# An attention and feed-forward kernel: the last unit's rounds in orders of their own, and GpSimd scaling the last chunk's other heads

**Profile.** One profiled execution on the slowest core, in us unless ns is written; L12 is line 12 of the kernel. 1 busy time (PEld: TensorE's weight loads), 2 busy tenths in 40 slices (PEclk: granted clock), 3 DMA queues, 4 the chain that ended last, 5 costly groups with the idle time before them and its releaser, 6 DMA issues. The chain is left out here.

```text
span 798.8 us, 14559 instructions
## 1 busy us (share of the span) xinstructions
PE 782.0 (98%) x5232; PEld 480.3 (60%) x5232; DVE 568.7 (71%) x1021; ACT 496.7 (62%) x686; POOL 411.7 (52%) x472
## 2 busy tenths in 40 slices
PE   8999999999989999999999999999999999999997
PEld 4678788888756555555555555555555555555545
DVE  5876546446567877777777777777878777777747
ACT  4576466463633767666677775777766667766582
POOL 3978679574651453421666434175553326736233
PEclk9999999999999999999999999999999999999999
DMA  9263444353531222333223544333344333444322
GB/s 319 80 198 106 156 160 137 128 132 131 198 96 54 63 72 54 108 93 121 86 72 119 163 150 122 96 108 117 109 112 145 100 97 100 133 133 148 117 84 73
DMA packets 61247, 95.71 MB, mean 120 GB/s; under 512 B 10552, under 2 KB 27640, under 8 KB 61176
## 3 DMA queue, kind: packets, MB, share of 16 engines
q1 hardware_dynamic: 59176, 92.42, 37.4%
q10 hardware_dynamic: 2000, 2.36, 0.9%
HBM read 57.54 MB, written 36.95 MB: 118 GB/s over the span
## 5 line engine op out<-in xcount | busy, mean ns | idle before, releaser
L1624 ACT ACTIVATE probs<-ps 128x1024 f32<-128x1024 f32 (+1 forms) x320 | 291.9, 938 | 93.0 <-PE ps L1476 91.4
L1741 DVE TENSOR_REDUCE mx<-ps 128x4 f32<-128x1024 f32 (+1 forms) x192 | 216.4, 1134 | 60.7 <-PE ps L1453 36.0
L1334 POOL TENSOR_SCALAR_AFFINE_SELECT probs<-probs 128x256 f32<-128x256 f32 (+1 forms) x192 | 93.0, 488 | 252.3 <-ACT probs L1624 251.9
L1736 DVE CUSTOM_DVE_ANT_0 ps<-ps,tri 128x512 f32<-128x512 f32 (+1 forms) x256 | 153.8, 652 | 49.1 <-PE ps L1453 49.1
L1498 PE MATMUL ps<-probs,v_ones 128*32 128x512 f32 (+3 forms) x1584 | 157.1, 486 | 0.5 <-POOL probs L1334 0.3
L1476 PE MATMUL ps<-q_s,k_s 64*128 64x512 f32 (+3 forms) x768 | 144.0, 400 | 2.7 <-DVE mx L1741 1.4
L1453 PE MATMUL ps<-k_s,q_s 48*128 48x512 f32 (+3 forms) x768 | 133.5, 379 | 2.8 <-DVE mx L1736 1.5
L1476 PEld LDWEIGHTS ps<-q_s,k_s 64*128 64x128 f32 x768 | 67.3, 185 | 101.6 <-issue 57.1
L431 PE MATMUL ps<-xh,wug_hi 128*128 128x512 f32 x256 | 106.5, 416 | 1.6 <-DVE rot L986 1.0
L486 POOL TENSOR_TENSOR a_sb<-a_sb,u_sb 128x512 f32<-128x512 f32 x64 | 82.5, 1299 | 42.6 <-DVE a_sb L472 21.0
L1453 PEld LDWEIGHTS ps<-k_s,q_s 48*128 48x128 f32 x768 | 68.8, 185 | 58.6 <-ACT probs L1624 38.6
(11 more groups left out here) (151 smaller groups left out, 1055.8 us busy)
## 6 DMA issues: line engine op xcount, KB each, us to landing
scr_qk<-kinds SPq DMA_DIRECT2D x64, 256.0 KB, 2.4
q_s<-scr_qk SPq DMA_DIRECT2D x64, 128.0 KB, 2.8
k_s<-scr_qk SPq DMA_DIRECT2D x64, 128.0 KB, 2.9
scr_heads<-o_raw SPq DMA_DIRECT2D x30, 256.0 KB, 2.1
scr_v<-v_st SPq DMA_DIRECT2D x16, 256.0 KB, 2.9
q_s<-scr_qk SPq DMA_DIRECT2D x64, 64.0 KB, 2.9
k_s<-scr_qk SPq DMA_DIRECT2D x64, 64.0 KB, 3.0
v_raw<-scr_v SPq DMA_DIRECT2D x16, 256.0 KB, 2.8
```

Of the source, the lines that this page charges most:

```text
L1334: pool.affine_select(out=part, in_=part, compare_op=ALU.is_ge, fill=0.0, base=0, pattern=pattern, channel_multiplier=-1).then_inc(cut, 1)
L1624: act.activation(probs[:, n % 2, p, :, 0:w], ps[:, bank:bank + 2, 0:w], ACT.Exp, scale=SCALE).then_inc(exp_ok, 1)
L1736: last = dve.tensor_tensor_reduce(part_of, part_of, sh.tri[:, CH - w:CH], 1.0, LOWEST, ALU.add, ALU.max, mx[:, v % 2, kind, h, i % TPC:i % ...
L1741: last = dve.tensor_reduce(out[:, :, pairs[0]:pairs[0] + n], ps[:, banks[0]:banks[0] + 2, 0:n * w].rearrange('p e (x k) -> p e x k', x=n), ...
```

**Old kernel.**

- time, median of 3: 798.6 us
- profiled execution, its own time: 800.55 us
- its span: 798.8 us
- TensorE busy: 782.0 us (98%)
- VectorE busy: 568.7 us (71%)
- ScalarE busy: 496.7 us (62%)
- GpSimd busy: 411.7 us (52%)

**Computes.**

```python
x = L0_attn_X                       # (4, 1024, 256) float32
xn = layernorm(x)
# attention: 16 heads of 16, rotary on q and k, causal softmax
s = softmax(causal(rope(xn @ Wq.T) @ rope(xn @ Wk.T).T * 16 ** -0.5)) @ (xn @ Wv.T) @ Wo.T
# feed-forward: Hadamard-rotated weights, 1024 hidden features
g = silu(ffn(xn))
return x + s * g
```

**Patch.** The last five rounds get an order each; in the last round and behind it VectorE, ScalarE and GpSimd follow lists written out by hand. For chunk 7 the scaling of the other heads and their high part go from VectorE to GpSimd, and their projection is made over the whole 512 columns (`Y0`, `Y1`) rather than in two halves. SyncE stores the heads of the unit before ahead of chunk 6's broadcast load. `MASKED` is empty, so what depends on it is as before.

```diff
-ORDER_END = 'S0 S1 V0 R H S2 S3 J0 J1 J2 J3 V1'
+ORDER_END = (
+    'S0 J1 J2 S1 H V0 R S2 J0 S3 V1 J3',
+    'J3 S0 S1 V0 S2 J2 J0 S3 J1 V1',
+    'S0 S1 D0 S2 V0 S3 V1',
+    'S0 S1 V0 S2 V1 S3',
+    'S0 P0 S1 V0 P1 S2 S3 V1 E0 D1 V2 E1 D2 Y0 F0 Y1 F1 G0 G1',
+)
...
+        elif kind == 'D':
+            new.append(('divide', min(LAST - 1 + int(k), LAST), int(k)))
+        elif kind in 'PY':
+            new.append(('piece', LAST if kind == 'Y' else LAST - 1, int(k)))
+        elif kind in 'EFG':
+            new.append(('end piece', 'EFG'.index(kind), int(k)))
...
                 if z == END:
+                    store_heads(NU - 2, 1)
                     spread_inverse(LAST - 1)
-                    store_heads(NU - 2, 1)
...
         def _(pool):
...
+            def high_part(ch):
+                pool.wait_ge(scaled, ch + 1)
+                pool.wait_ge(high, ch)
...
+                for rows, o in parts_of(ch):
+                    last = pool.tensor_copy(high_of(ch)[rows, o], heads_of(ch)[rows, o])
+                last.then_inc(high, 1)
...
-            for z in range(NROUND):
+            for z in range(END + 2):
...
-            for o in range(DC):
-                add_x(LAST - 1, o)
-            pool.wait_ge(fin_high, 2)
-            pool.wait_ge(divided, 2)
...
-            for o in range(DC):
-                add_last_x(pool, 1, o)
+            scale_heads(LAST - 1)
+            scale_heads(LAST)
+            cut_ahead(NU - 1, 7, 0)
+            cut_ahead(NU - 1, 7, 1)
+            cut_ahead(NU - 1, 8, 0)
+            high_part(LAST)
+            cut_ahead(NU - 1, 8, 1)
+            cut_ahead(NU - 1, 9, 0)
+            cut_ahead(NU - 1, 9, 1)
+            early_half_low()
+            add_x(LAST - 1, 0)
+            add_x(LAST - 1, 1)
+            add_last_x(pool, 1, 0)
+            add_last_x(pool, 1, 1)
...
         def _(pe):
...
-            end_piece(0, 1)
-            sums_to_rows(1)
-            weigh(NU - 1, NS - 1)
-            piece(LAST, 0, 1)
-            sums_to_rows(2)
-            piece(LAST, 1, 1)
-            piece(LAST, 0, 2)
-            for o in range(DC):
-                end_piece(1, o)
-            piece(LAST, 1, 2)
-            for o in range(DC):
-                end_piece(2, o)
...
         def _(act):
...
+            exponentials(NU - 1, 8, 1)
+            end_high(0)
+            exponentials(NU - 1, 9, 0)
+            exponentials(NU - 1, 9, 1)
+            take_last_heads(1)
+            take_last_heads(2)
+            end_high(1)
+            end_high(2)
...
         def _(dve):
...
             for z in range(NROUND):
-                if z == END + 2:
-                    take_heads()
-                    high_part(LAST - 1)
-                    invert(LAST)
-                    low_part(LAST - 1)
...
-                if z == END + 3:
-                    end_high(0)
-                    end_low(0)
-                    scale_heads(LAST)
-                    high_part(LAST)
-                    low_part(LAST)
-            for o in range(DC):
-                gate_piece(LAST - 1, o)
+            take_heads()
+            invert(LAST)
+            divide(0)
+            high_part(LAST - 1)
+            low_part(LAST - 1)
+            low_part(LAST)
+            end_low(0)
+            gate_piece(LAST - 1, 0)
             divide(1)
+            gate_piece(LAST - 1, 1)
             divide(2)
+            gate_last(1, 0)
             end_low(2)
-            for m in (1, 2):
-                for o in range(DC):
-                    gate_last(m, o)
-            for o in range(DC):
-                add_last_x(dve, 2, o)
+            gate_last(1, 1)
+            gate_last(2, 0)
+            gate_last(2, 1)
+            add_last_x(dve, 2, 0)
+            add_last_x(dve, 2, 1)
```

More of the change, by code:

```diff
@@ L202 @@
         jobs_at[z] += [('piece', ch, o) for o in range(DC)]
-jobs_at[END + 2].append(('divide', LAST - 1, 0))
-for o in range(DC):
-    jobs_at[END + 3 + o].append(('piece', LAST - 1, o))
 for z in range(NROUND):
@@ L257 @@
 kept_open = False
+MASKED = ()
+END_BANKS = {('divide', LAST - 1, 0): KEPT, ('piece', LAST - 1, 0): 4, ('piece', LAST - 1, 1): KEPT,
+             ('divide', LAST, 1): LATE_HALVES[0][0], ('divide', LAST, 2): LATE_HALVES[1][0],
+             ('piece', LAST, 0): PAIR_A[0], ('piece', LAST, 1): PAIR_A[1]}
 for z in range(NROUND):
@@ L266 @@
         others.sort(key=lambda j: j[0] == 'turn')
-    shape = ORDER_T[r] if not now else ORDER_END if not tiles else ORDER_F[r]
+    shape = ORDER_T[r] if not now else ORDER_END[r] if not tiles else ORDER_F[r]
     order, acts, dves = ([], [], [])
@@ L279, in take @@
             acts.append(what)
-        if what[0] in ('tile', 'turn', 'piece', 'divide'):
+        if what[0] in ('tile', 'turn') or what[0] == 'piece' and what[1] < LAST - 1:
             dves.append(what)
     turn_pairs = [PAIR_A, PAIR_B]
-    spare = [4, KEPT] if z < NROUND - 1 else [KEPT, 4]
     ends_kept = kept_open or any(j[0] == 'down' for j in others)
@@ L294 @@
             u, s = now
-            if k == '1':
+            if k == '2':
+                new.append(('weigh', u, s + 1))
+            elif k == '1':
                 new.append(('weigh', u, s))
@@ L306 @@
         elif kind == 'J':
-            if k == '0' and z == NROUND - 1:
-                new.append(('end piece', 0, 0))
             new += others[:1] if k == '0' else others[1:2] if k == '1' else others[2:3] if k == '2' else others[3:]
+        elif kind == 'D':
[4 more added lines that the diff above has]
+            new.append(('end piece', 'EFG'.index(kind), int(k)))
         for what in new:
@@ L325 @@
                         bank = KEPT
+                    elif j in END_BANKS:
+                        bank = END_BANKS[j]
                     elif not tiles and now:
-                        bank = spare[0] if kind in ('piece', 'down') else KEPT
-                        if bank == KEPT and kept_open:
-                            bank = 4
+                        bank = 4 if kind == 'piece' or kept_open else KEPT
                     else:
@@ L333 @@
                     assert bank != KEPT or not kept_open
-                    if now and not tiles and kind == 'piece':
-                        spare.reverse()
                     bank_of[j] = bank
@@ L357 @@
 assert sum(j[0] == 'down' for z in range(END, NROUND) for j in jobs_at[z]) <= 3
-for m in (1, 2):
-    bank_of['divide', LAST, m] = PAIR_B[m - 1]
-    give(('divide', LAST, m), PAIR_B[m - 1:m])
-for o in range(DC):
-    bank_of['piece', LAST, o, 1] = PAIR_A[o]
-    give(('piece', LAST, o, 1), (PAIR_A[o],))
-    bank_of['piece', LAST, o, 2] = LATE_HALVES[o][0]
+assert not any(dve_of[END + 2:])
 HID_AT = 16512
@@ L1136, in second_block @@
         inv_ok, scaled, high, low = (sem('inv_ok'), sem('scaled'), sem('o_high'), sem('o_low'))
-        early_low = sem('early_low')
+        early_low, end_gated = (sem('early_low'), sem('end_gated'))
         piece_ok, gated_ok, res_ok = (sem('piece_ok'), sem('gated_ok'), sem('res_ok'))
@@ L1153, in heads_stored @@
             eng.wait_ge(o_out[c][b % 2], 16 * (NG * (b // 2) + g + 1))
-        end_bank = lambda m, o: bank_of['piece', LAST, o, m] if m else bank_of['piece', LAST - 1, o]
+        end_bank = lambda m, o: bank_of['piece', LAST, o] if m else bank_of['piece', LAST - 1, o]
         def add_last_x(eng, m, o):
             cols = FIN[m][1]
-            eng.wait_ge(gated_ok, DC * (LAST + m - 1) + o + 1)
+            eng.wait_ge(end_gated, DC * (m - 1) + o + 1)
             eng.wait_ge(rest_in, 48)
@@ L1323, in cut_ahead @@
             def cut_ahead(u, s, p):
-                if not diagonal(s):
+                if not diagonal(s) or (u, s) in MASKED:
                     return
@@ L1354, in scale_heads @@
                 last.then_inc(scaled, 1)
+            def high_part(ch):
+                pool.wait_ge(scaled, ch + 1)
+                pool.wait_ge(high, ch)
+                if ch == LAST - 1:
+                    pool.wait_ge(piece_ok, DC * ch)
+                for rows, o in parts_of(ch):
+                    last = pool.tensor_copy(high_of(ch)[rows, o], heads_of(ch)[rows, o])
+                last.then_inc(high, 1)
             def low_part(ch):
+                if ch >= LAST - 1:
+                    pool.wait_ge(low, ch)
                 pool.wait_ge(high, ch + 1)
@@ L1370, in add_x, with early_half_low @@
                 pool.tensor_tensor(res[:, o, :], res[:, o, :], x_of(ch, o), op=ALU.add).then_inc(res_ok, 1)
+            def early_half_low():
+                pool.wait_ge(fin_high, 2)
+                pool.wait_ge(divided, 2)
+                pool.tensor_tensor(fin_lo[:, LAST % QC, FIN[1][1]], o_raw[LAST % QC][:, FIN[1][1]],
+                                   fin_hi[:, LAST % QC, FIN[1][1]].bitcast(F32), op=ALU.subtract).then_inc(early_low, 1)
             def constants():
@@ L1403, in _ @@
                     low_part(at(z, 'low'))
```

(72 more changed lines are left out.)

**Effect.** The kernel now needs 0.57% more time.

The kernel after took 803.75 us, the median of 4 runs (802.5 to 804.74), against 798.79 us before (4 runs, 798.08 to 799.17). The ratio is 1.0057, with a 95% interval of 1.0045 to 1.0069: slower by about 5 us, and outside the range that was forecast. The profiled executions took 804.74 and 800.55 us, each more than its median; their spans are 803.0 and 798.8 us.

The account below looks back on a forecast made before the run. The prediction took the end to be set by a relay of waits over VectorE in the last 35 us, not by TensorE. Its terms, -2.8 + 2.2 + 1.6, gave +1.0 us: 799.6 us, range 797.0 to 801.4.

Parts of the forecast that it names:

- The landing of the inverses moves forward by 2.8 us: Chunk 7's relay: store first, denominators loaded 2.5 to 3 us sooner, inverses land about 780.2 instead of 783.02; minus 2.8 us.
- Between landing and low part the path grows by 2.2 us: Behind the landing: GpSimd scales, cuts three times, casts twice, 5.0 us, against VectorE's 2.8 us before; plus 2.2 us.
- Then VectorE waits for three matmuls, and gates 1.6 us later than before: Before the gate: VectorE's low part of chunk 6's last heads, 0.69, then three matmuls, about 0.9; plus 1.6 us.
- TensorE can't weigh step 7 before 783.5, nor ScalarE finish the exponentials before 786: Step 7's cuts stand behind the DMA: weighing not before about 783.5 us, step 9's exponentials not before about 786.
- After the gate the same work in nearly the same order: Two divisions, gates and adds at the end: same work in nearly the same order, no term in the sum.
- The case for slower, 801.4 us: Denominators' load queues behind broadcasts, landing moves only 1 us, GpSimd delays TensorE and last exponentials; slower by over 0.2%: 0.33.

**Why the prediction was wrong.**

**The main cause.** The change made the kernel 5.0 us slower, because it put chunk 7's scaling and cast on GpSimd in front of work that others wait for. With these two steps given back to VectorE and nothing else changed the kernel took 797.63 us instead of 803.75, 6.1 us less, and 1.1 us less than before the change. The 6.1 us have two parts:

- *The wait, 2.5 us.* The cuts of step 7 stood on GpSimd behind a scaling that itself waited for a DMA. TensorE had nothing to do for 2.53 us (779.6 to 782.1). Counted from the last unit's first scores, step 7 was weighed after 24.05 us, and after 21.53 us with VectorE scaling. In both kernels TensorE then works without a break until the last matmuls, so what is late there stays late.
- *The clock, 2.9 to 3.6 us.* In that wait TensorE's granted clock fell from 1.00 to 0.50 (2.4 to 1.2 GHz), and stayed there until 791.3 us, through 9 us of unbroken work. With the wait filled by 12 throwaway matmuls, which added work and brought nothing forward, the clock stayed at 1.00 and the kernel took 800.78 us, 2.9 us less (each against the kernel before, run beside it). That is a lower bound, since the filling ended 1 us behind the cuts and held TensorE up itself; 6.1 less 2.5 gives 3.6 us (an estimate). In the traced execution, at 804.74 us the slowest of four, it was 3.9 us: from step 7's weighing to VectorE's first gate (the first product with the gate, for chunk 6) 8.89 us, against 4.99 with the wait filled and 5.00 with VectorE scaling, both at a clock of 1.00.

With GpSimd still scaling, but cutting step 7 before it, the kernel took 800.55 us. The wait of 2.53 us was gone and the traced clock stayed at 1.00, yet this is 2.9 us more than with VectorE scaling: there the high part reached VectorE late, its two low parts ended at 785.6, and TensorE waited 1.77 us for them.

**Steps of the prediction.**

- *The landing of the inverses moves forward by 2.8 us, by storing the heads ahead of the broadcast loads.* Right in kind and nearly in size: the data were used 4.3 us earlier by the clock of the trace, 3.3 us counted from the last unit's first scores. The way there was another: the store landed 2.2 us after its issue instead of 5.1, so the denominators' load went out at 766.25 instead of 771.20, which is more than the 2.5 to 3 us forecast. But this load then took 4.3 us to land, and VectorE inverted them 3.4 us earlier (770.54 against 773.90).
- *Between landing and low part the path grows by 2.2 us, since GpSimd scales at 2.50 us, cuts three times and casts twice.* Right: from 778.72 to 783.52 it is 4.8 us, where it had been 2.9, so plus 1.9. The Trainium skill, page GPSIMD Engine Reference, section Engine selection, calls GpSimd about twice as slow as VectorE for elementwise work with two inputs. The trace agrees: the same scaling took 2.51 us on GpSimd, and 1.28 us on VectorE with the step given back; before the change it took 1.73 us there, beside cuts on GpSimd.
- *Then VectorE waits for three matmuls, and gates 1.6 us later than before.* This is the step that failed. The estimate took the three matmuls of the end piece as ready to start. They stood in TensorE's order behind the projection of chunk 6, step 9's scores and step 8's weighing, all of which had been held up. From the end of chunk 7's low part (784.9), where the first gate had followed at once before the change, to the gate (791.0) it took 6.1 us: the term was mis-sized by 4.5 us. Most of that is the clock. At 1.00 the stretch from step 7's weighing to the gate took 5.0 us, which would put this gate at 787.1 and the term at 2.2 us (an estimate from the two runs at full clock). So in the traced execution 0.6 us of the miss are the order on TensorE, and 3.9 us the clock.
- *TensorE can't weigh step 7 before 783.5, nor ScalarE finish the exponentials before 786.* Both waits were foreseen; step 7 was weighed at 782.10, 1.4 us sooner than said, and the exponentials were done at 789.06. But the sum did nothing with it. It priced the wait at zero, as TensorE was not what ended last, and did not ask what a TensorE that had stood still would run at. Behind the wait TensorE was what ended last: the chain followed back from the end runs over it from 782.10 to 799.28 us. The Trainium skill, page TensorE: Matmul & The Clock Gate, section Loop structure matters more than you think, says that matmuls kept back to back hold the clock and a long wait lets it drop. The two traces agree in the direction: 0.50 behind the wait, 1.00 where the wait was filled.
- *After the gate the same work in nearly the same order.* Right: from the first gate to the last add 9.05 us before (787.16 to 796.21) and 9.47 after (790.99 to 800.46), plus 0.4.
- *The case for slower, 801.4 us: the denominators' load queues behind the broadcasts, the landing moves by only 1 us, and GpSimd holds up TensorE and the last exponentials.* The last of these happened, but it needed no late landing: the landing moved by more than three, and the kernel was slower still. The cause lay behind the landing.

**The sum, as the traces have it.** Counted from the last unit's first scores (759.06 and 758.05): landing -3.3, scaling to low part +1.9, low part +0.1, wait for the gate +6.1, gate to last add +0.4, together +5.3 us (rounded after adding). The profiled execution came to this stage 1.0 us earlier, so 4.3 of it show between the two last adds, and 4.2 between the two spans (the medians are 5.0 apart). Only the fourth term is far from the forecast. With 2.2 us in its place, the estimate for full clock, the sum would be +1.4, close to the +1.0 of the forecast.

**What is not settled.** Why VectorE has to wait for TensorE at the gate even at full clock was read from the order and the timeline, not tested by moving the end piece. How the 6.1 us divide is bounded, not measured, as the filling held TensorE up too. What keeps the kernel with the cuts moved ahead 2.9 us behind was read from its chain. Nor was the early store run by itself; the gain of 1.1 us with VectorE scaling is that of all the rest of the change together.

**What to carry to other kernels.**

Before work is moved to an engine with room, look at what stands behind it in that engine's order: a step that waits for a DMA holds up every small cut or copy after it, and here the busy share (GpSimd 52%) said nothing of that. Put what others wait for ahead of it, and ask how late the moved step's own result then comes: moving the cuts ahead cured the first (800.55 us instead of 803.75) and not the second (797.63 with VectorE scaling). If a wait comes to stand on TensorE, price the work behind it at the lower clock as well, and read the granted clock in windows of 1 or 2 us, since the mean over the run (0.993 against 0.998) hardly shows it.

**What the runs showed of the hardware.**

In the kernel after, the clock fell sooner than it came back. TensorE went idle at 779.6 us and the granted clock fell at about 781.0; work began again at 782.1, and the clock came back at 791.3. In the run with step 7's cuts moved ahead of the scaling TensorE was idle twice, for 0.69 us up to 783.17 and for 1.77 us up to 785.79, with 0.86 us of work between, and the clock stayed at 1.00 (the first number is TensorE's busy time in 2 us, the third from the end the clock):

```profile
782.00:784.00 2.00, 1.31 (x23) 0.74 (x20) 1.25 (x2) 1.51 (x2) 1.85 (x4) 1.00 0.00 0
784.00:786.00 2.00, 0.23 (x4) 0.24 (x2) 1.65 (x2) 0.37 (x1) 1.11 (x2) 1.00 0.04 8
```

That profiled execution took 800.55 us. Three of the nine runs of this kernel took about 1.3 us longer, with mean clocks of 0.997 to 0.998, and three of the 24 runs of the kernel before took about 1.3 us longer too, with 0.996 to 0.998. Where in those runs the clock was lower no trace shows.

GpSimd and VectorE slow each other. Before the change VectorE took 1.73 us to scale chunk 7's heads while GpSimd cut step 9 beside it. In the run in which VectorE scaled again it took 1.28 us, and there two cuts of GpSimd, which come to 0.82 us alone, took 1.42 us together beside the scaling and the cast behind it. Later in that run a cut that takes 0.41 us alone took 0.81 beside a VectorE subtraction:

```profile
779.67 1.50 DVE L1844 TENSOR_TENSOR wug_lo<-late,wug_lo 128x512 fp32r<-128x512 f32 x2
...
779.82 0.81 POOL L1337 TENSOR_SCALAR_AFFINE_SELECT probs<-probs 128x256 f32<-128x256 f32 x1 [0.52 <-ACT probs L1645]
```

The Trainium skill, page SBUF — State Buffer, section Who interferes with whom, bears on this: `tensor_tensor` with both inputs in SBUF contends with GpSimd's reads. These rows agree in kind; no run here separates the port from the rest.
